# Expert stage of a decoder kernel: down products and the copies of their results in odd routing slots

**Profile.** The page is one execution under the profiler, slowest core; times in us unless marked ns, Lnnn a source line. Parts: engine busy times, 40 slices in busy tenths (PEclk is TensorE's granted clock), DMA queues, the critical chain, the costliest instruction groups (busy, mean ns, idle before and its releaser), DMA issues. The chain is left out here.

```text
span 1591.1 us, 31337 instructions
## 1 busy us (share of the span) xinstructions
PE 1241.6 (78%) x10843; PEld 954.9 (60%) x10843; DVE 1263.3 (79%) x3527; ACT 876.6 (55%) x1803; POOL 582.3 (37%) x790
## 2 busy tenths in 40 slices
PE   0889999999996999985577878749999999525423
PEld 0857778878874777763465656627777777412213
DVE  6569999999983999983446455359999999569986
ACT  0646666656653555541344535458999999544423
POOL 3015454554542555540001011146666666100013
PEclk9989999999997999995578778859999999756655
DMA  4100000000001000004000000000000000000002
GB/s 110 30 1 2 2 2 1 2 2 1 1 2 43 23 21 22 21 1 162 1 2 2 2 2 2 2 14 14 15 14 14 14 14 14 14 0 0 0 27 79
DMA packets 30253, 27.67 MB, mean 17 GB/s; under 512 B 3837, under 2 KB 27296, under 8 KB 30115
## 3 DMA queue, kind: packets, MB, share of 16 engines
q1 hardware_dynamic: 27728, 23.70, 5.1%
q10 hardware_dynamic: 2386, 2.15, 0.4%
HBM read 21.65 MB, written 4.19 MB: 16 GB/s over the span
## 5 line engine op out<-in xcount | busy, mean ns | idle before, releaser
L1038 POOL TENSOR_TENSOR g_var_eps<-g_mv,g_eps 128x8 f32<-128x8 f32 x8 | 1.6, 205 | 284.3 <-DVE g_mv L1289 284.3
L620 DVE SCALAR_TENSOR_TENSOR a_cv<-a_pad,a_convh,a_th 128x256 f32<-128x256 f32 x128 | 76.3, 618 | 2.8 <-ACT a_th L404 2.6
L518 PEld LDWEIGHTS a_p<-a_xdt,a_mix 64*64 64x64 f32 x2048 | 62.5, 135 | 26.0 <-issue 26.0
L1539 PE MATMUL d_p<-d_hc,e_gate_up 128*128 128x256 f32 x256 | 70.2, 397 | 1.8 <-ACT d_hc L1490 0.8
L330 POOL TENSOR_TENSOR a_xdt<-a_xt,a_edt 128x448 f32<-128x448 f32 x32 | 31.0, 970 | 110.5 <-ACT a_xt L418 110.5
L1555 PE MATMUL d_p<-e_down,d_mm 128*128 128x128 f32 x512 | 70.4, 280 | 1.3 <-DVE d_mm L1639 1.3
L1546 PE MATMUL d_p<-d_hc,e_gate_up 128*128 128x256 f32 x256 | 69.5, 394 | 0.1
L492 PE MATMUL a_p<-a_mix,a_after 128*128 128x512 f32 x128 | 68.5, 617 | 0.8 <-ACT a_mix L410 0.8
L518 PE MATMUL a_p<-a_xdt,a_mix 64*64 64x28 f32 x2048 | 65.9, 217 | 2.3 <-POOL a_xdt L330 2.3
L1299 DVE TENSOR_SCALAR c_chosen<-c_p 128x512 f32<-128x512 f32 x32 | 39.7, 1265 | 34.9 <-PE c_p L1140 34.9
L639 DVE TENSOR_TENSOR a_mix<-a_mix,a_gm 128x512 f32<-128x512 f32 x64 | 65.4, 1064 | 1.1
(11 more groups left out here) (293 smaller groups left out, 4313.0 us busy)
## 6 DMA issues: line engine op xcount, KB each, us to landing
b_ctxT<-in_ctxT SPq DMA_DIRECT2D x32, 128.0 KB, 2.0
c_f<-in_f SPq DMA_DIRECT2D x4, 1024.0 KB, 12.7
d_ctxT<-in_ctxT SPq DMA_DIRECT2D x32, 128.0 KB, 2.0
out_x<-g_X SPq DMA_DIRECT2D x16, 256.0 KB, 2.3
a_w_in<-in_w_in SPq DMA_DIRECT2D x1, 516.0 KB
c_result<-in_wvT ACTq DMA_DIRECT2D x1, 512.0 KB, 5.2
c_result<-in_wout ACTq DMA_DIRECT2D x1, 512.0 KB, 7.3
e_gate_up<-in_gate_up SPq DMA_DIRECT2D x1, 512.0 KB, 5.7
```

The costliest lines, as they stand in the source:

```text
L518: ins = pe.matmul(flat(lo[:, :, :])[rows, at:at + HP], mix[rows, h, j, q, :], xdt[rows, h, j, HP * q:HP * q + HP], start=True, stop=True)
L620: dve.scalar_tensor_tensor(dst[:, h, c, :].rearrange("p (b s) -> p b s", b=BPT), pad[:, h, c, :, q:q + SEQ], convh[:, c, q:q + 1], src[:, ...
L1539: ins = pe.matmul(flat(half(lo, c)), gu[:, 2 * n + c, :], hc[:, h, 1, :], start=True, stop=True)
```

**Timings so far.**

| | before |
|---|---|
| time, median of 3 (lowest to highest) | 1594.99 us (1593.3 to 1597.92) |
| profiled execution | 1592.87 us |
| its span | 1591.1 us |
| mean granted TensorE clock | 0.87 |
| TensorE matmul busy | 1241.6 us (78%) |
| VectorE busy | 1263.3 us (79%) |
| ScalarE busy | 876.6 us (55%) |
| down products, L1170, from 620 to 1010 us | 39.9 us busy |
| up products, L1156, from 620 to 1010 us | 25.8 us busy |

**Task.**

```python
x = x + _L0_ffn_ref(_layernorm(x, axis=-1), ...)

grouped = x.reshape(B, g, t, d)                        # groups of t = 32 tokens
logits = jnp.einsum('bgtd,des->bgtes', grouped, controller) + tie
perm = (logits == jnp.max(logits, axis=-3, keepdims=True)).astype(x.dtype)
dispatched = jnp.einsum('bgtd,bgtes->bgesd', grouped, perm)
inner = jax.nn.relu(jnp.einsum('bgesd,desf->bgesf', dispatched, f1) + bias)
intermediate = jnp.einsum('bgesf,esfd->bgesd', inner, f2)
out = jnp.einsum('bgesd,bgtes->bgtd', intermediate, perm)
```

**Change tried.** The down product of batch b and the copies of its results leave the end of even slot 2b+2 for odd slot 2b+3. On TensorE the down product now stands between `take_back` and `route` of that slot. Up products stay in even slots. In the instruction streams nothing else moves; in the chunk without routing the order is the same as before.

```diff
@@ scalar
                     for s in range(SLOTS):
                         if c + 1 < CHUNKS:
                             route(c + 1, s)
-                        if s % PER == 0 and PER <= s <= CT:
+                        if s % PER == 1 and s > PER:
                             take_results(c, s // PER - 1)
@@ tensor
                             take_back(c + 1, s - 2)
                         if s % PER == 0 and s < CT:
                             up(c, s // PER)
+                        if s % PER == 1 and s > PER:
+                            down(c, s // PER - 1)
                         if c + 1 < CHUNKS:
                             route(c + 1, s)
-                        if s % PER == 0 and PER <= s <= CT:
-                            down(c, s // PER - 1)
```

**Forecast.** A loop through all three engines (transpose, copy, logits, selection, transpose of the choice) was taken to set the pace, with no engine full. Pairs 8 us plus chunk ends 6.4 us made about 14 us: 1609 us, from 1600 to 1619.

**After the run.** The edit cost 1.6% of the run time.

| | before | after |
|---|---|---|
| time, median (lowest to highest) | 1594.2 us (1593.3 to 1597.92), 4 runs | 1619.54 us (1616.85 to 1622.53), 4 runs |
| ratio to before, 95% interval | | 1.0155 (1.0126 to 1.0184) |
| profiled execution, its span | 1592.87 us, 1591.1 us | 1616.85 us, 1615.0 us |
| mean granted TensorE clock | 0.87 | 0.862 |

A forecast was written before the change was run, and what follows sets the result against it.

The forecast's parts named there:

- The even half of a pair: Even slot: the selection sets its end, so removing the down product moves the next transpose of a choice hardly at all.
- the 1.41 us wait for the copy of the choice: Odd slot: TensorE waits 1.41 us behind 1.94 us of result copies on ScalarE; the change removes that wait.
- a longer down product: Odd slot, replacing the wait: 1.85 us becomes 2.45 us, 0.6 us more, or 2.3 us more at the lower clock.
- The loss at the chunk ends: Last down product now waits for selection and transpose, delaying the next chunk: three times 2.1 us, 6.4 us.
- the size of the loss per pair: Nine pairs, three per chunk with routing: 0.9 us each, 8 us, with the lower clock likely in some pairs.
- The base of the forecast: A pair of slots before the change: taken as 10.2 us, from 805.41 to 815.63.
- The strongest way to the other side: Clock stays high into next even slot; pairs gain 0.7 us each, cancelling chunk ends: 1594 us; within 0.3% had chance 0.13.

**Why the prediction was right in direction and low in size.**

The main cause of the 25 us: taking the down product out of the even slot leaves TensorE idle for 2.0 to 2.5 us there. The down product, now on the loop that sets the pace, runs behind that gap wholly or in part at 1.2 GHz, and takes 3.4 us on average in place of 2.2. With this gap filled by products of the identity whose results nobody reads, the changed kernel took 1583.8 us in place of 1619.5. With the waits of both orders filled in this way, the orders differ by 7 us, without by 25: by this comparison about 18 us hang on the clock.

That division is rough, because the kernel before with its waits filled still ran some pairs of slots at the low clock. Where both ran at full clock, a pair took 9.6 against 8.9 us and a chunk end 6.7 against 4.9 us. For nine pairs and three ends that makes about 12 us for the order alone, an estimate from these traces, and leaves about 13 us to the clock.

Point by point, where a pair is an even slot and the odd slot behind it, and a choice is the expert selection of one tile:

- The even half of a pair was not to become shorter, because the selection on VectorE and not the down product ended it. It held in eight of the nine pairs, at 6.0 to 6.1 us from one transpose of a choice to the next, before and after. In the first pair of the first chunk the down product had ended it, and 7.58 us became 6.06.
- That the 1.41 us wait for the copy of the choice would go, and a longer down product stand in its place, held. Moving the copies alone, and leaving the down products in place, cut that wait to 0.47 us in all nine pairs and made the kernel 13 us faster (1577.9 us); the move of the down products costs 38 us on top of it, by the ratios.
- The loss at the chunk ends was forecast at 2.1 us, three times. It measured 2.12 us three times, and with the last down product of each chunk put back the kernel was 6.9 us faster by the ratios (1609.9 us).
- The step that failed is the size of the loss per pair: 0.9 us, on the ground that the down product would meet the lower clock in some pairs. It measured 2.0 us (96.83 to 114.88 us for nine pairs). The nine down products took 3.69, 3.69, 3.19, 3.26, 2.29, 3.56, 3.14, 3.69 and 3.69 us, so every one met the lower clock for at least a part. The transpose and the logits behind them ran low as well, 2.98 us to the next transpose of a choice where it had been 2.31 us, and this was not in the sum. Worked out for one pair at the low clock: 0.37 + 3.62 + 2.98 = 6.97 us against 4.16 us, 2.8 us more; the sum had 2.3 us for it.
- The base of the forecast, 10.2 us for a pair, was that of six pairs only, and these lost 2.6 us each. The first pair of each chunk took 11.3 to 13.0 us before the change, in part at the low clock already, and lost 0.9 us on average; that this equals the forecast is luck.
- The strongest way to the other side, a clock that stays high into the next even slot, did not come about: the granted clock of the three stretches of pairs was 0.70 to 0.77 before and 0.55 to 0.64 after. That way does exist: with the copies moved alone, two of the nine pairs had an up product of 1.10 us in place of 1.94.

The time was therefore 1619.5 us, half a microsecond above the range of 1600 to 1619 us and 10.5 us above the 1609 us called likeliest; 10 us is what nine pairs of 2.0 us make over nine of 0.9.

The Trainium skill, page "TensorE: Matmul & The Clock Gate", section "Loop structure matters more than you think", says that the loop nest decides whether matmuls stay at the full clock, and shows a loop with a long wait for a DMA before each matmul as the bad case. The runs agree on the loop's order, and show it for waits on another engine: the same instructions in another order ran at a mean clock lower by about 0.15 in the pairs, and additional work in the wait brought it back.

What stays open: how the clock's part divides was read from the traces and not measured by a kernel of its own. Of the 15.4 us by which TensorE's busy time in the pairs grew, 10.3 us are in the down products and the rest in the transposes and logits; the up products took 1.94 us in both orders.

**What to carry to other kernels.**

Where TensorE waits for other engines in every step, look at what a product does for the clock as well as at what it hides: one that ran free in a gap held the gap closed. Moving it may open a gap, and then price it and all that follows on the loop at the lower clock, in every step and not in some. Read also how the first steps of a loop differ from the steady ones: here three of nine pairs were longer before the change, and lost less by it. When a change moves work on two engines, try each half alone: here the copies were worth 13 us by themselves, and the loss came with the other half.

**What the runs showed of the hardware.**

- The clock fell behind idle gaps of only 2.0 to 2.5 us in six of the nine pairs of the changed kernel; in the other three it read 0.50 in the gap and behind it. In one gap of 2.49 us the granted clock reads 1.00, and over the 4.0 us of work behind it 0.54; the price appears in the instructions after the wait.
- The 128x128 fp32 transposes followed the granted clock: a pair of them took 0.69 us at the low level and 0.44 us at the full one.
- Useless work in a wait made both orders faster: six products of the identity in each of twelve gaps took the changed kernel from 1.0155 to 0.9947 of the time before, and the kernel before, filled in the same way, to 0.9904.
